# Values and ones matmuls of the first nine head groups issued key block by key block over three slots each

**Profiler page.** How to read it: one execution, slowest core, us unless ns; L and a number is a source line. 1 busy time by engine, 2 the same in 40 slices (tenths; PEclk the granted TensorE clock), 3 DMA queues, 4 the chain that set the end, 5 groups by cost and what they waited for, 6 DMA issues and landing times.

```text
span 242.8 us, 6780 instructions; the slowest of 8 cores (240.1 to 242.8 us)
## 1 busy us (share of the span) xinstructions
PE 221.2 (91%) x2592; PEld 169.0 (70%) x2592; DVE 148.9 (61%) x463; ACT 156.7 (65%) x428; POOL 89.8 (37%) x143
## 2 busy tenths in 40 slices
PE   6857498988877999999999999999999999999995
PEld 6724265766656888788567888876788786588863
DVE  2597548778786757687998696569756502810004
ACT  3595457766778877997867889888678642033310
POOL 6332746666748845784412222222221210000000
PEclk9999979999999999999999999999999999999999
DMA  5678735752764575226112300000110000110002
GB/s 130 148 171 220 195 96 164 194 150 83 209 187 128 149 198 141 86 86 183 41 43 80 77 24 3 0 3 0 46 45 4 3 0 3 43 43 3 0 3 86
DMA packets 12336, 21.03 MB, mean 87 GB/s; under 512 B 2256, under 2 KB 2512, under 8 KB 12304
## 3 DMA queue, kind: packets, MB, share of 16 engines
q1 hardware_dynamic: 12304, 20.60, 30.8%
HBM read 13.38 MB, written 2.10 MB: 64 GB/s over the span
## 4 chain that ended last, share of the span: by engine, by line
PE 77%; DVE 7%; ACT 7%; issue 3%; DMA 2%; SPq 2%; POOL 1%; DVEq 0%; ACTq 0%; POOLq 0%
PE f_bank L905 33%; PE f_bank L924 9%; PE o_bank L1038 8%; PE t_bank L971 7%; PE s_bank L1013 5%; PE f_bank L939 3%; PE t_bank L1051 3%; PE m_bank L884 3%; PE m_bank L860 2%; ACT probs_t L585 2%; DMA keys<-packed_k 2%; DVE masked L758 2%; PE f_bank L979 1%; ACT masked L596 1%; PE s_bank L998 1%
## 5 line engine op out<-in xcount | busy, mean ns | idle before, releaser
L758 DVE CUSTOM_DVE_ANT_0 masked<-s_bank,mask 128x256 f32<-128x256 f32 (+1 forms) x128 | 61.4, 487 | 28.6 <-PE s_bank L1013 26.2
L585 ACT ACTIVATE probs_t<-t_bank 128x256 f32<-128x256 f32 (+1 forms) x128 | 54.7, 434 | 5.4 <-PE t_bank L971 5.0
L562 ACT ACTIVATE hq<-f_bank,b_sb 128x256 fp8e4<-128x256 f32 x64 | 30.4, 474 | 37.5 <-PE f_bank L905 37.4
L482 POOL TENSOR_SCALAR_AFFINE_SELECT probs_t<-probs_t 128x512 f32<-128x512 f32 x48 | 31.1, 663 | 62.0 <-ACT probs_t L585 61.8
L1013 PE MATMUL s_bank<-keys,queries 96*128 96x256 f16 (+1 forms) x128 | 39.0, 304 | 8.2 <-DMA keys<-packed_k 3.2
L596 ACT ACTIVATE masked<-masked,nbias 128x256 f32<-128x256 f32 (+1 forms) x80 | 44.2, 553 | 0.4 <-DVE nbias L758 0.4
L971 PE MATMUL t_bank<-queries,keys 128*128 128x128 f16 x320 | 39.4, 221 | 5.3 <-ACT queries L589 3.8
L971 PEld LDWEIGHTS t_bank<-queries,keys 128*128 128x128 f16 x320 | 24.1, 98 | 22.5 <-ACT probs_t L585 11.0
L905 PE MATMUL f_bank<-xt_hi,w_hi 128*128 128x256 f16 x256 | 38.4, 272 | 0.1
L905 PE MATMUL f_bank<-xt_hi,w_lo 128*128 128x256 f16 x256 | 38.4, 272 | 0.0
L905 PE MATMUL f_bank<-xt_lo,w_hi 128*128 128x256 f16 x256 | 38.4, 272 | 0.0
(11 more groups left out here) (108 smaller groups left out, 297.1 us busy)
## 6 DMA issues: line engine op xcount, KB each, us to landing
w_raw<-in_L_ffn_w SPq DMA_DIRECT2D x16, 256.0 KB, 3.2
y<-in_L_ffn_w SPq DMA_DIRECT2D x16, 256.0 KB, 3.2
x<-in_x SPq DMA_DIRECT2D x8, 256.0 KB, 3.9
ctx_sb<-in_ctx SPq DMA_DIRECT2D x8, 256.0 KB, 4.0
queries<-packed_q SPq DMA_DIRECT2D x14, 128.0 KB, 2.7
out_y<-y SPq DMA_DIRECT2D x7, 256.0 KB, 2.1
keys<-packed_k SPq DMA_DIRECT2D x12, 128.0 KB, 2.6
queries<-packed_q SPq DMA_DIRECT2D x14, 64.0 KB, 2.6
```

The costliest lines, as they stand in the source:

```text
L482: nc.gpsimd.affine_select(out=corner, in_=corner, compare_op=ALU.is_ge, fill=0.0, base=0, pattern=[[0, GRP], [-1 if before else 1, P]], ch ...
L562: nc.scalar.activation(hq[:, f, s % 2, :], f_bank[(f + 1) % 2][:, 0:HALF * P], ACT.Relu, bias=b1_sb[:, f:f + 1], saturate=False).then_inc( ...
L585: nc.scalar.activation(probs_t[:, u % PROBS, h % GRP, 0:width * P], tile[:, 0:width * P], ACT.Exp, scale=SCALE).then_inc(expt_done, 1)
L758: nc.vector.tensor_tensor_reduce(masked[:, m % 3, 0:width * P], tile[:, 0:width * P], mask[:, col:col + width * P], scale, BIG, ALU.add, A ...
```

**Starting point.**

| | before |
|---|---|
| median of 3 runs | 243.09 us (242.78 to 243.25) |
| the profiled execution, its own time | 244.52 us |
| span of its slowest core, of all cores | 242.8 us, 240.1 to 242.8 us |
| busy, TensorE | 221.2 us (91%) |
| busy, ScalarE | 156.7 us (65%) |
| busy, VectorE | 148.9 us (61%) |
| busy, GpSimd | 89.8 us (37%) |
| chain that ended last, share of TensorE | 77% |
| granted TensorE clock, the eight cores | 0.979 to 0.993 of full speed |

**Reference program.**

```python
def attention(q, k, v):                      # 16 heads of 32 columns
    scale = 1.0 / np.sqrt(dh)
    mask = (jnp.abs(idx[:, None] - idx[None, :]) <= 128)
    w = jnp.einsum('bhnd,bhmd->bhnm', qh, kh) * scale
    w = w * mask + NEG * (1.0 - mask)
    w = jax.nn.softmax(w, axis=-1)
    return jnp.einsum('bhnm,bhmd->bhnd', w, vh)

def ffn(x, w1, b1, w2, b2):
    h = jax.nn.relu(jnp.einsum('bsd,hd->bsh', x, w1) + b1)       # 512 -> 2048
    hq = float_quantize(h, 4, 3)
    out = jnp.einsum('bsh,dh->bsd', hq, float_quantize(w2, 4, 3)) + float_quantize(b2, 5, 10)
    return float_quantize(out, 5, 10)

# x, ctx: (16, 512, 512) f32
x = x + jnp.tanh(g_xattn[0]) * attention(_layernorm(x), ctx, ctx)
x = x + jnp.tanh(g_ffn[0]) * ffn(_layernorm(x), w1, b1, w2, b2)
```

**Patch.** The values of groups 0 to 8 are issued by key block, one in each of the slots 4u + 14, 4u + 15 and 4u + 16 (a group with two key blocks needs the first two), and their ones one slot behind each. Before, both stood whole in slot 4u + 16. The ones of these groups go to columns 0 to 127 of `f_bank[0]`, which holds no feed-forward data yet, and ScalarE copies them from there in slot 4u + 18, the slot in which it did before, now ahead of the slot's exponent and with a wait for the ones alone. The key blocks of the ones come in the order of the values, the block's own first. Groups 9 to 31 stay as they are; the arithmetic is the same.

```diff
+SPREAD = 9
     def ones_due(t):
-        return [u for n, g, u in unit(t, ONES_LAG, BLOCKS) if sums_on_pe(u)]
+        return [u for n, g, u in unit(t, ONES_LAG, BLOCKS) if SPREAD <= u and sums_on_pe(u)]
+
+    def steps_due(t, at):
+        return [(n, g, u, step) for step in range(3) for n, g, u in unit(t - step, at, BLOCKS)
+                if u < SPREAD and step < window(n % BLK)[1]]
...
+                for n, g, u in unit(t, ONES_LAG + 1, BLOCKS):
+                    if u < SPREAD:
+                        act.wait_ge(sums_done, u + 1)
+                        if u % GROUPS == 0 and u > 0:
+                            act.wait_ge(sums_picked, u // GROUPS)
+                        nc.scalar.activation(sums_t[:, u % GROUPS * P:(u % GROUPS + 1) * P], f_bank[0][:, 0:P],
+                                             ACT.Copy).then_inc(sums_copied, 1)
...
+            def values(n, g, u, steps):
+                lo, width, _ = window(n % BLK)
+                own = n % BLK - lo
+                order = [own, *(i for i in range(width) if i != own)]
+                if 0 in steps:
+                    pe.wait_ge(expt_done, GRP * (u + 1))
+                    if g == 0 and n > 0:
+                        pe.wait_ge(out_copied, n)
+                for step in steps:
+                    j = order[step]
+                    if step > 0:
+                        pe.wait_ge(sel_done, last_select(u) - width + 1 + step)
+                    for h4 in range(GRP):
+                        at = (g * GRP + h4) * DH
+                        last = nc.tensor.matmul(o_bank[h4 * DH:(h4 + 1) * DH, g * P:(g + 1) * P],
+                                                ctx_sb[n // BLK][:, lo + j, at:at + DH],
+                                                probs_t[:, u % PROBS, h4, j * P:(j + 1) * P],
+                                                start=(step == 0), stop=(step == width - 1))
+                if width - 1 in steps:
+                    last.then_inc(pv_done, 1)
+
+            def with_ones(u, to, steps):
+                n = u // GROUPS
+                own = n % BLK - window(n % BLK)[0]
+                order = [own, *(i for i in range(width_of(u)) if i != own)]
+                for step in steps:
+                    j = order[step]
+                    if step > 0:
+                        pe.wait_ge(sel_done, last_select(u) - width_of(u) + 1 + step)
+                    for h4 in range(GRP):
+                        last = nc.tensor.matmul(to[h4 * DH:(h4 + 1) * DH], ones[:], probs_t[:, u % PROBS, h4, j * P:(j + 1) * P],
+                                                start=(step == 0), stop=(step == width_of(u) - 1))
+                if width_of(u) - 1 in steps:
+                    last.then_inc(sums_done, 1)
...
+                for n, g, u, step in steps_due(t, PV_LAG - 2):
+                    values(n, g, u, range(step, step + 1))
                 for n, g, u in unit(t, PV_LAG, BLOCKS):
-                    (the values of the whole group)
+                    if u >= SPREAD:
+                        values(n, g, u, range(width_of(u)))
+                for n, g, u, step in steps_due(t, PV_LAG - 1):
+                    if step == 0:
+                        if u == 0:
+                            pe.wait_ge(ones_ready, 1)
+                            pe.wait_ge(k_even_first, 2)
+                            pe.wait_ge(k_odd_first, 2)
+                        else:
+                            pe.wait_ge(sums_copied, u)
+                    with_ones(u, f_bank[0][:, 0:P], range(step, step + 1))
                 for u in ones_due(t + 1):
                     k = T_TILES.index(t + 1)
                     wait_t_bank(k)
-                    (the ones of the whole group)
+                    with_ones(u, t_bank[k % 2][:, SPARE:SPARE + P], range(width_of(u)))
```

**Forecast.** TensorE was taken as the limit from slot 54 on, with earlier waits to fill: 6.8 us at most, less 2.0 for late ones and 1.5 for VectorE, leaves 3.3, so 243.1 to 239.8 us, between 237.6 and 242.0.

**After the run.** Run time stayed within half a per cent, down by 0.45%.

| | before | after |
|---|---|---|
| median, 17 runs each, taken in turn | 244.03 us | 242.41 us |
| ratio after / before | | 0.9955, 95% interval 0.9934 to 0.9976 |
| spans of the eight cores, profiled execution | 240.1 to 242.8 us | 238.4 to 240.8 us |
| busy, TensorE, on the slowest core | 221.2 us (91%) | 227.5 us (94%) |

The kernel got faster by 0.45%, about 1.1 us (0.6 to 1.6 by the interval; the two medians lie 1.6 apart), where 3.3 us were forecast; the time lies above the range.

The account below looks back on a forecast made before the run.

Parts of the forecast that it names:

- TensorE is the limit after slot 60, so savings pass through: Feed-forward part from slot 54: TensorE busy 155.06 of 156 us, so what earlier slots save comes straight off the end.
- the crowded slot starved ScalarE: Every fourth slot, six pieces take TensorE 1.45 us in one slot; ScalarE then idles 1.49 us before copying the sums.
- The 12.3 us: ScalarE's idling before its copies of the sums over the stretch read, 3.8 us of it in one wait at the start.
- up to 6.8 us: Nine groups, slots 14 to 50: four two-block groups save 0.48 us each, five three-block groups 0.97, at most.
- one window of 9 us (7.25 busy): Window before the feed-forward part, from which the prediction read that TensorE waits for ScalarE and has room.
- A slip of the sum: The saving for a two-block group was taken as 2/4 of about 0.97 us, 0.48 us.
- 2.0 us given back by the copy that waits for late ones: Three-block groups: the copy waits for ones behind a score matmul and, up to slot 39, a filler; roughly 0.4 us each.
- 1.5 us lost to VectorE: VectorE, 7.24 of 9 us busy before the feed-forward part, becomes the limit in part of the slots, taking 1.5 us.
- The opposite side,: Late ones and corner waits hold ScalarE as before, TensorE pays for more matmul changes: 243.9 us; chance of slower 0.06.
- corner waits: Part of the opposite side: extra waits for the corners that GpSimd clears, holding ScalarE; no size of its own.

**Why the prediction was right in direction and wrong in size.**

**The main cause.** The change is faster by 1.1 us and not by 3.3 because spreading the pieces filled TensorE instead of its waits. In slots 20 to 48, the same 491 matmuls in both kernels, TensorE's idle time fell by 3.2 us (3.37 to 0.17), but it was busy 3.0 us longer (30.11 to 33.09), and only 0.22 us came off the stretch. The added time sits in the trips between 128-column matmuls and the 32-column ones of values and ones, 25 trips in place of 7. Splitting the values from the work behind them within the same slots made a slot 1.47 us long in place of 1.23, and slots 20 to 48 2.88 us longer by twelve trips and a piece: 0.22 to 0.24 us a trip.

**What gave the gain up to slot 60 was something else.** With values and ones left whole in their old slot, and only the ones' bank and the copy's wait changed, the same 491 matmuls took 32.97 us, less than with the whole change (33.26). Slots 12 to 60 at full clock took 59.0 to 60.0 us before, 58.4 to 58.9 in that kernel, and 58.4 to 59.2 with the whole change. The prediction gave this part nothing, so that its direction was right is in part luck. As a whole that kernel was not shown to be faster (0.9992, interval 0.9960 to 1.0025), and 5 of its 80 cores had a mean clock of 0.973 or less, against none of 136 with the change. Why the clock stays up with spread pieces is open.

The Trainium skill, in "TensorEngine Tiling (Array Packing)", section "Key Properties", says that changing the tiling mode, not just the tile, drains TensorE. The 0.22 to 0.24 us per trip in this case agree with that; no run here tells the drain from other costs of a trip.

**Right: TensorE is the limit after slot 60, so savings pass through.** Slots 60 to 127 take 100.00 us in both kernels, on every core within 0.02 us.

**Right: the crowded slot starved ScalarE.** The waits ahead of its copies of the sums went from 9.3 us on an ordinary core of before to 6.0 on the same core after, between 29 and 70 us. The 12.3 us that the prediction read hold a single wait of 3.8 us that no other core had; in it TensorE's scores stood 3.2 us behind a transfer of keys.

**Wrong, and the step that failed: that the pieces would move into time in which TensorE waited anyway, at no cost, for up to 6.8 us.** Two errors are in this step. It took a piece as costing 0.24 us wherever it stands, while a piece that stands alone costs 0.43. And it took TensorE's room from one window of 9 us (7.25 busy) that has no fillers. In slots 24 to 36, which have them, TensorE was already busy 13.19 of 14.24 us, and there the change made things slower by 0.53 us; it gained 0.39 in slots 20 to 24 and 0.35 in slots 36 to 48. With the fillers left out of both kernels the change is worth 1.04 us in slots 20 to 48 and not 0.22. What spreading can give here is about 1 us, an estimate: slots 12 to 60 took 57.67 us where the pieces are spread and the copy comes a slot later, 58.64 where they are whole (four and five cores). A slip of the sum is small beside this: of a two-block group's four pieces the old slot keeps one and not two; the slot ahead of it has two.

**Wrong in size: 2.0 us given back by the copy that waits for late ones.** Put a slot later for seven groups, it gave 0.20 us in slots 20 to 48 and 0.53 behind them, 0.7 in all. That is most of what the spreading was worth.

**Wrong: 1.5 us lost to VectorE.** With the fillers taken out, slots 20 to 48 of the changed kernel got another 1.8 us shorter, so neither VectorE nor ScalarE had stopped it at 33.2 us.

**The opposite side,** 243.9 us through late ones, corner waits and more changes between small and full matmuls, did not come, though its last part, the changes of matmul size, was real at 0.22 to 0.24 us each. How much of the missing 2.2 us the trips alone hold is not settled: with the ones put into the slot of their values, nine trips fewer, TensorE was busy 1.1 us less in slots 20 to 48, but the stretch was only 0.11 us shorter, since its less even slots brought waits back.

**What to carry to other kernels.**

Spreading a burst of matmuls into smaller ones buys evenness with a fixed price per piece that stands alone, here about 0.2 us; count the changes between matmul shapes, and set their sum against the idle time of TensorE in the very slots that receive them, not in a quieter window. If a change carries a side change (here the bank and what the copy waits for), run the side change alone: here it gave what the whole gave up to slot 60. Compare a stretch between two points at which the same work is done, and check it by a second engine's events: one reading here gave 0.89 us and the other 0.22. Read more than one core before taking a wait as typical: the slowest one may have had an accident of its own. When a kernel becomes fuller, try its fillers again: here the changed kernel without most of them took 0.9866 of the time of before, with them 0.9955.

**What was not expected of the hardware.**

The fillers have changed sides. Without those of slots 14 to 39 the kernel before went from 243.79 to 245.16 us (ratio 1.0035), and its mean clock over all cores and runs from 0.987 to 0.976. In slots 36 to 40 one core had a granted clock of 0.81 and another 1.00, and the first took 1.58 us longer. Without the same fillers the changed kernel went from 242.41 to 241.01 us, with a mean clock of 0.990 against 0.988. At full clock the fillers cost time in both: slots 20 to 48 were 1.0 us shorter without them in the kernel before and 1.8 in the changed one. What differs is the clock that goes with their absence, and so the same fillers help one order of these matmuls as a whole and harm the other.
